# Second edge stage of a two-layer graph network: eight row sets, gather lead falling from seven batches to four, scatter rows written by VectorE into the table GpSimd reads

## The chip, the cores and the metric

One Trainium2 chip, one of its cores. The metric is device time in microseconds (us) of one execution. Engines: TensorE (PE), VectorE (DVE), ScalarE (ACT), GpSimd (POOL), SyncE (SP).

## What is computed

`x` is 50000 x 128, float32; there are 50000 edges (`src`, `dst`), sorted by `dst`, each with a type of three and a type of eight. Two graph layers, each before its own LayerNorm and ReLU:

```
h = relu(layernorm(x))
x = x + L0(h)      # per edge: attention over 8 heads, then segment_sum by src
h = relu(layernorm(x))
hr = einsum('nd,rdo->rno', h, weight)            # 8 relations
msg = hr[edge_type_8, src]
agg = segment_sum(msg, dst, 50000)
x = x + relu(agg + h @ self_loop_weight + bias)
```

The change is in the part that computes `msg` and `agg`.

## The kernel before, in words

The edges are padded to 98 batches (NB) of 512: 128 partitions x 4 (J). Three parts follow one another. Stage one does the attention layer per batch and adds its results into `x1` in HBM with indirect DMAs (`gather`, `scatter`, L493 to L529; GpSimd's program there is written out by hand with no loop). **Stage two**, the subject here, does the relations. The third part goes over all nodes and writes the output.

Stage two, per batch b:

- GpSimd gathers 4 x 128 rows of `x1` into `hg` (L531), by one indirect DMA per 128 rows. Their row numbers come from `g_idx`, into which VectorE copied four columns of the table `gather_idx` (`gather2_rows`, L862). A set of `hg` has four tiles; there are SETS = 4 sets, and the set of batch b is free again when TensorE has turned batch b-4 (`rT_psum`).
- VectorE takes the moments of the rows (`row_moments`, L869), ScalarE their deviation and the normalised rows (`row_deviation`, `row_normalise`), TensorE turns them and multiplies by the eight relation weights (`rel_product`), VectorE and ScalarE mask by the edge's relation and VectorE adds up over relations (`rel_mask`, `rel_add_up`).
- Edges of a batch with the same target are added by TensorE with a 0/1 matrix (`rel_sums`, L1497), and all but the first of them are sent to spare rows. VectorE works that out (`rel_repeats`, L902): 0/1 matrix `same`, counts, `moved`, and the key (L936), a float row number. `rel_scatter_rows` (L938) casts it to the integers `s_idx` or `s_idx_b` once the scatters of two batches before are done.
- ScalarE copies the sums from PSUM to `summed` or `summed_b` (`rel_sums`, L1218), when the scatters that last read that buffer are done.
- GpSimd adds the four tiles into `agg` in HBM by four indirect DMAs (`scatter2`, L544). Before the first and the third it waits until every earlier scatter has landed (`added2`).

The engines run their own programs in order; semaphores order them among each other. GpSimd's order (`body2`, L553) is: two gathers of batch b+4, two scatters of b, two gathers of b+4, two scatters of b. The bodies of the other engines (`rel_body`, L966, L1237, L1511) work on several batches at once. In body b, VectorE takes the moments of b+2 and ScalarE, in this order, does

```
rel_mask(b, u, 0)
rel_mask(b, u, 1)
row_deviation(b + 2, u)
rel_mask(b, u, 2)
rel_turned(b + 1, 1 - u)
rel_sums(b - 1, 1 - u)
rel_mask(b, u, 3)
row_normalise(b + 2, (q + 2) % SETS, u)
```

On VectorE, the stage begins with the rows of batch 0 (`rel_stage`, `rel_repeats`) and the moments of 0 and 1. GpSimd begins it when the last scatter of stage one has landed (`added`).

Of the kernel before, what the change touches and what calls it, by code (L numbers as in the profile page):

```python
# [46 lines left out]
SETS = 4  # L47
# [6 lines left out]
def is_past(b, k):  # L54

    return not isinstance(b, int) or b >= k
# [13 lines left out]
def build(nc, x, src, dst, et3, et8, wqT, bqC, wkT, bkR, wvT, bvC, embT, woT, bo, wrel, wself, bias1, out):  # L70
# [8 lines left out]
    with ctx:  # L79
        def sb(name, shape, dt=F32):  # L80
            return ctx.enter_context(nc.sbuf_tensor(name, shape, dt))
# [62 lines left out]
        g_idx = sb("g_idx", [P, AHEAD * 2 * J], I32)  # L144
# [44 lines left out]
        s_idx = sb("s_idx", [P, J], I32)  # L189
        s_idx_b = sb("s_idx_b", [P, J], I32)  # L190
# [93 lines left out]
        g2idx = sem("g2idx")  # L284
# [26 lines left out]
        sidx2 = sem("sidx2")  # L311
# [34 lines left out]
        r_idx = [s_idx, s_idx_b]  # L346
        r_key = [mx[:, 0:J], den[:, 0:J]]
# [12 lines left out]
        CONSTS = 8  # L360
        ROUNDS = (NB - AHEAD) // AHEAD * AHEAD
# [98 lines left out]
        def _(pool):  # L460
# [70 lines left out]
            def gather2(b, q, j):  # L531
                nc.gpsimd.indirect_dma_start(  # L532
                    hg[:, J * q + j, :], None, x1,
                    bass.IndirectOffsetOnAxis(ap=g_idx[:, J * q + j:J * q + j + 1], axis=0)
                ).then_inc(gathered2[q], 16)

            def gather2_may_start(b):
                now, before = counts(pool, b + 1, b - SETS + 1)
                pool.wait_ge(const_pool, CONSTS)
                pool.wait_ge(g2idx, now)  # L540
                if is_past(b, SETS):
                    pool.wait_ge(rT_psum, before)

            def scatter2(b, u, j):  # L544
                before, = counts(pool, 16 * (J * b + j))
                pool.wait_ge(const_pool, CONSTS)
                if (is_past(b, 1) or j > 1) and j % 2 == 0:
                    pool.wait_ge(added2, before)
                nc.gpsimd.indirect_dma_start(  # L549
                    agg, bass.IndirectOffsetOnAxis(ap=r_idx[u][:, j:j + 1], axis=0),  # L550
                    r_sum[u][:, j, :], None, compute_op=ALU.add).then_inc(added2, 16)

            def body2(b, q):  # L553
                u = q % 2
                if exists(b + SETS):
                    gather2_may_start(b + SETS)
                    gather2(b + SETS, q, 0)
                    gather2(b + SETS, q, 1)
                pool.wait_ge(sum2, b + 1)
                pool.wait_ge(sidx2, b + 1)  # L560
                scatter2(b, u, 0)
                scatter2(b, u, 1)
                if exists(b + SETS):
                    gather2(b + SETS, q, 2)
                    gather2(b + SETS, q, 3)
                scatter2(b, u, 2)
                scatter2(b, u, 3)
# [3 lines left out]
            for b in range(SETS):  # L571
                gather2_may_start(b)
                for j in range(J):
                    gather2(b, b % SETS, j)
            for b in range(SETS):
                body2(b, b)
            with pool.Fori(SETS, NB - 9, SETS) as b:
                for q in range(SETS):
                    body2(b + q, q)
            for b in range(NB - 6, NB):  # L580
                body2(b, b % SETS)
# [6 lines left out]
        def _(dve):  # L588
# [273 lines left out]
            def gather2_rows(b, q):  # L862
                if is_past(b, SETS):
                    dve.wait_ge(gathered2[q], 16 * J * (b // SETS) if isinstance(b, int) else b * 16 - 16 * q)
                nc.vector.tensor_copy(g_idx[:, J * q:J * (q + 1)],
                                      gather_idx[:, bass.ds(b, 1), 0:J].rearrange("p b j -> p (b j)")
                                      ).then_inc(g2idx, 1)

            def row_moments(b, q, v):  # L869
                arrived, biased = counts(dve, b * 16 + 64 - 16 * q, b - 1)  # L870
# [31 lines left out]
            def rel_repeats(b, u):  # L902
# [31 lines left out]
                if is_past(b, 2):  # L934
                    dve.wait_ge(sidx2, b - 1)
                nc.vector.tensor_tensor(r_key[u], moved[:], r_edge[u][:, 0:J], ALU.add).then_inc(key2, 1)  # L936

            def rel_scatter_rows(b, u):  # L938
                dve.wait_ge(key2, b + 1)
                if is_past(b, 2):  # L940
                    dve.wait_ge(added2, 16 * J * (b - 1))
                nc.vector.tensor_copy(r_idx[u][:], r_key[u]).then_inc(sidx2, 1)


# [21 lines left out]
            def rel_body(b, q):  # L966
# [12 lines left out]
                if exists(b + SETS):  # L979
                    gather2_rows(b + SETS, q)  # L980
                if exists(b):
                    rel_add_up(b, u, 1)
                    rel_scatter_rows(b, u)
# [6 lines left out]

            dve.wait_ge(key_kept, NB)
            for v in range(AHEAD):
                dve.wait_ge(gathered[v], 32 * J * len(range(v, NB, AHEAD)))
            for b in range(SETS):
                gather2_rows(b, b)
# [11 lines left out]
            for b in range(NB - 6, NB + 1):  # L1007
                rel_body(b, b % SETS)
# [25 lines left out]
        def _(act):  # L1034
# [230 lines left out]
            for b in range(NB - 6, NB + 1):  # L1265
                rel_body(b, b % SETS)
# [24 lines left out]
        def _(pe):  # L1291
# [241 lines left out]
            for b in range(NB - 6, NB + 1):  # L1533
                rel_body(b, b % SETS)
# [66 lines left out]
```

## Time and profile before

| | us |
|---|---|
| median of three runs | 3493.55 |
| lowest, highest | 3488.05, 3497.69 |
| the profiled execution | 3495.38 |
| its span, first to last instruction | 3493.5 |
| mean granted TensorE clock | 0.953 of full speed |

| engine | busy us | share of the span | instructions |
|---|---|---|---|
| PE | 2824.0 | 81% | 41360 |
| DVE | 2902.3 | 83% | 7825 |
| ACT | 2680.0 | 77% | 6427 |
| POOL | 2580.5 | 74% | 2030 |

Stage two begins at 1926.54 us of the span (its first gather) and its last scatter is issued at 3222.98. How to read the rows below: in a timeline each row is a start, a duration, the engine, the line of the program, the operation with what it writes and reads (`hg<-x,g_idx` is a gather, `agg<-summed,s_idx` a scatter), a count, and in brackets the engine's idle time before it with what ended it. "issue" means nothing that the profile shows was waited for. POOL's busy time of a DMA_INDIRECT is the time in which it writes the descriptors; the transfer lands later. `x<-` and `<-x` stand for the HBM table `x1`.

### The profile page before, as it was taken

Reading aid. Unit: us, or ns where it says so; the run is one execution under the profiler, and the core shown is the slowest. Engines: PE = TensorE matmul, PEld = TensorE weight load, DVE = VectorE, ACT = ScalarE, POOL = GpSimd, SP = SyncE. Lnnn points to the kernel's source line nnn. Section 1 sums busy time; section 2 is a strip of 40 time slices with the busy share of each in tenths; the row PEclk is TensorE's granted clock in tenths of the full one; section 3 lists DMA queues with packets and bytes.
Section 4 is the critical chain, followed back from the end, with each engine's and each line's share of the span. In section 5 each row is a group of like instructions: output and inputs, shape, how many; then the busy total and the mean of one; then the engine's idle time right before and its main releaser. Section 6 shows DMA issues by size and latency. Waiting matters only on the chain. (4 is left out here: it accounts for less than half of the span.)

```text
span 3493.5 us, 112179 instructions
## 1 busy us (share of the span) xinstructions
PE 2824.0 (81%) x41360; PEld 2036.2 (58%) x41360; DVE 2902.3 (83%) x7825; ACT 2680.0 (77%) x6427; POOL 2580.5 (74%) x2030
## 2 busy tenths in 40 slices
PE   3799989888988888888886687787777787776766
PEld 2677777777777777777775344344434444343665
DVE  5688888888888888888874688888888888886998
ACT  3688888888888888888884577777777777775776
POOL 7777777777777777777773678888888888886332
PEclk9899999999999999999997899999999999998788
DMA  7644444444444444444443333333333333333787
GB/s 262 182 85 84 84 85 85 86 86 83 85 84 84 84 84 85 83 82 85 82 81 53 76 41 41 41 41 41 40 41 41 41 41 40 41 41 44 261 296 269
DMA packets 356660, 311.77 MB, mean 89 GB/s; under 512 B 61884, under 2 KB 315601, under 8 KB 355896
## 3 DMA queue, kind: packets, MB, share of 16 engines
q0 software_dynamic: 150528, 128.58, 26.2%
q1 hardware_dynamic: 203054, 180.37, 17.1%
q10 hardware_dynamic: 2954, 1.61, 0.2%
q14 instruction: 100, 0.82, 0.1%
q8 instruction: 24, 0.39, 0.0%
HBM read 156.06 MB, written 128.47 MB: 81 GB/s over the span
## 5 line engine op out<-in xcount | busy, mean ns | idle before, releaser
L499 POOL DMA_INDIRECT hg<-in_x,gather_idx x784 | 816.9, 1042 | 238.9 <-issue 237.0
L1492 PE MATMUL psum<-w_rel,hTs 128*128 128x512 f32 x784 | 408.4, 646 | 143.4 <-DVE own_sc L952 106.9
L532 POOL DMA_INDIRECT hg<-x,g_idx x392 | 391.5, 999 | 129.7 <-issue 129.7
L1492 PE MATMUL psum<-w_rel,hTd 128*128 128x512 f32 x784 | 393.1, 625 | 111.2 <-DVE own_sc L952 84.6
L1132 ACT COPY k_blk<-psum 32x1024 f32<-32x1024 f32 x392 | 393.5, 1004 | 42.5 <-PE psum L1326 34.9
L1119 ACT COPY a_blk<-a_turned 32x1024 f32<-32x1024 f32 x392 | 408.9, 1043 | 9.5
L515 POOL DMA_INDIRECT x<-summed,s_rows x196 | 324.6, 1656 | 104.8 <-issue 51.9
L515 POOL DMA_INDIRECT x<-summed_b,s_rows x196 | 324.3, 1655 | 102.4 <-issue 47.9
L549 POOL DMA_INDIRECT agg<-summed,s_idx x196 | 315.6, 1610 | 77.9 <-issue 56.5
L549 POOL DMA_INDIRECT agg<-summed_b,s_idx_b x196 | 315.0, 1607 | 70.8 <-issue 59.4
L1492 PEld LDWEIGHTS psum<-w_rel,hTs 128*128 128x128 f32 x784 | 139.9, 198 | 332.3 <-DVE own_sc L952 147.2
L1376 PE MATMUL psum<-a_blk,vT 128*32 128x128 f32 x6272 | 196.5, 278 | 139.9 <-issue 139.9
L1492 PEld LDWEIGHTS psum<-w_rel,hTd 128*128 128x128 f32 x784 | 135.2, 192 | 292.1 <-DVE own_sc L952 125.8
L1198 ACT ACTIVATE deviation<-mv,eps_col 128x4 f32<-128x4 f32 x98 | 29.2, 298 | 325.2 <-DVE mv L881 325.2
L1376 PEld LDWEIGHTS psum<-a_blk,vT 128*32 128x32 f32 x6272 | 172.3, 111 | 160.9 <-issue 160.7
L780 DVE TENSOR_TENSOR q_tok<-psum,bq_cols 128x512 f32<-128x512 f32 x196 | 125.9, 684 | 132.2 <-PE psum L1326 121.1
L1326 PE MATMUL psum<-hTd,wk 128*32 128x128 f32 x6272 | 218.3, 281 | 0.0
L1363 PE MATMUL psum<-k_blk,q_tok 128*32 128x128 f32 x6272 | 197.6, 274 | 23.3 <-issue 12.3
L1141 ACT ACTIVATE v_tok<-psum,bv_cols 128x128 f32<-128x128 f32 x784 | 213.5, 384 | 2.9 <-PE psum L1326 0.5
L876 DVE BATCH_NORM_STATS2 stats<-hg 128x6 f32<-128x128 f32 x392 | 85.5, 281 | 152.4 <-issue 128.7
L1411 PE MATMUL psum<-wo,m_dense 128*128 128x128 f32 x784 | 194.6, 331 | 21.1 <-DMA m_dense<-m_strip 21.1
L1326 PE MATMUL psum<-hTd,wv 128*32 128x128 f32 x6272 | 193.2, 274 | 21.3 <-DVE q_tok L780 17.8
(203 smaller groups left out, 7993.8 us busy)
## 6 DMA issues: line engine op xcount, KB each, us to landing
m_dense<-m_strip SPq DMA_DIRECT2D x1568, 32.0 KB
agg<-b_self SPq DMA_DIRECT2D x98, 256.0 KB
x<-in_x SPq DMA_DIRECT2D x20, 1250.0 KB
hg<-in_x,gather_idx POOLq DMA_INDIRECT x784
k_blk<-x SPq DMA_DIRECT2D x28, 448.0 KB, 3.7
a_blk<-x SPq DMA_DIRECT2D x28, 448.0 KB, 3.9
hg<-x,g_idx POOLq DMA_INDIRECT x392, 2.6
own_sc<-agg SPq DMA_DIRECT2D x14, 448.0 KB, 4.6
```

The lines of the kernel that those rows point to most:

```text
L499: nc.gpsimd.indirect_dma_start(hg[:, 2 * J * v + s, :], None, x, bass.IndirectOffsetOnAxis(ap=gather_idx[:, b, s:s + 1], axis=0)).then_inc ...
L515: nc.gpsimd.indirect_dma_start(x1, bass.IndirectOffsetOnAxis(ap=s_rows[:, b, j:j + 1], axis=0), r_sum[b % 2][:, j, :], None, compute_op=AL ...
L532: nc.gpsimd.indirect_dma_start(hg[:, J * q + j, :], None, x1, bass.IndirectOffsetOnAxis(ap=g_idx[:, J * q + j:J * q + j + 1], axis=0)).the ...
L549: nc.gpsimd.indirect_dma_start(agg, bass.IndirectOffsetOnAxis(ap=r_idx[u][:, j:j + 1], axis=0), r_sum[u][:, j, :], None, compute_op=ALU.ad ...
L1119: nc.scalar.copy(a_blk[s, :, c, :], a_turned[s]).then_inc(a_blocked, 1)
L1132: nc.scalar.copy(k_blk[s, :, j, :].rearrange("p n (h e) -> p n h e", h=H), by_head(ps_b[s, :])).then_inc(k_ready, 1)
L1141: last = nc.scalar.activation(by_group(v_tok)[:, :, h], by_head(ps_c[:])[:, :, h], ACT.Identity, bias=bv_cols[:, h:h + 1])
L1326: last = nc.tensor.matmul(dest[DH * s:DH * (s + 1), P * h:P * (h + 1)], w[:, DH * h:DH * (h + 1)], cols(s), start=(bias is None), stop=(bi ...
L1363: last = nc.tensor.matmul(ps_a[TOK * c:TOK * (c + 1), P * (g // 4):P * (g // 4 + 1)], q_tok[:, TOK * g:TOK * (g + 1)], k_blk[:, g].rearran ...
L1376: last = nc.tensor.matmul(ps_b[DH * j:DH * (j + 1), P * g8:P * (g8 + 1)], vT[:, TOK * n:TOK * (n + 1)], a_blk[:, n].rearrange("p c t -> p ...
L1411: nc.tensor.matmul(o, m_dense[:, 0, j, :], wo[:, 0, :], start=True, stop=False)
L1492: last = nc.tensor.matmul(y[:, 512 * a:512 * (a + 1)], r_T[u][:, P * j:P * (j + 1)], w_rel[:, 4 * a:4 * (a + 1), :].rearrange("p r o -> p ...
```

## The change

- SETS goes from 4 to 8, so `hg` holds eight batches; loops of the other engines take eight batches a turn.
- GpSimd reads its gather rows directly from `gather_idx`; `g_idx`, its semaphore and `gather2_rows` go.
- VectorE writes the key directly as integers into row b of the table `s_rows` (which held stage one's scatter rows), and GpSimd reads it from there; `s_idx`, `s_idx_b`, `rel_scatter_rows` and their waits go.
- As `s_rows` is still read by stage one's scatters, VectorE waits at the start of the stage until they have landed.
- GpSimd's program for the stage is written out with no loop. 28 gathers (seven batches) come before the first scatter; then after each two scatters come as many gathers as `gathered2_before` says, two or one.

```diff
--- before.py
+++ after.py
@@ -44,7 +44,7 @@
 TOK = EG * H
 NN = ROWS // (P * NT)
 SPLIT = 3
-SETS = 4
+SETS = 8
 AHEAD = 8
 LN_EXP_SET = 6
 EPS = 1e-5
@@ -141,7 +141,6 @@
         key_bits = sb("key_bits", [P, COLS], I32)
 
 
-        g_idx = sb("g_idx", [P, AHEAD * 2 * J], I32)
         stats = sb("stats", [P, 2 * NT, 6])
         mv = sb("mv", [P, 2 * NT, 2])
         var_e = sb("var_e", [P, 2 * NT])
@@ -186,8 +185,6 @@
         count = sb("count", [P, J])
         moved = sb("moved", [P, J])
         s_rows = sb("s_rows", [P, NB, J], I32)
-        s_idx = sb("s_idx", [P, J], I32)
-        s_idx_b = sb("s_idx_b", [P, J], I32)
         type_hot = sb("type_hot", [TR, J * P], BF16)
         out_e = sb("out_e", [P, J, D])
         summed = sb("summed", [P, J, D])
@@ -281,7 +278,6 @@
         targets_normal = sem("targets_normal")
 
 
-        g2idx = sem("g2idx")
         gathered2 = [sem(f"gathered2_{u}") for u in range(SETS)]
         row_stats = sem("row_stats")
         row_mv = sem("row_mv")
@@ -308,7 +304,6 @@
         count2 = sem("count2")
         moved2 = sem("moved2")
         key2 = sem("key2")
-        sidx2 = sem("sidx2")
         sum2 = sem("sum2")
         sums_set = sem("sums_set")
         added2 = sem("added2")
@@ -343,8 +338,6 @@
         r_sel = [out_e, out_b]
         r_same = [same, same_b]
         r_across = [across, across_b]
-        r_idx = [s_idx, s_idx_b]
-        r_key = [mx[:, 0:J], den[:, 0:J]]
         r_sum = [summed, summed_b]
         r_picked = [own_sc, a_tok, q_tok, v_tok]
 
@@ -358,6 +351,8 @@
         COPIES = 20
         PREP_STEPS = 35
         CONSTS = 8
+        FIRST_GATHERS_2 = 7
+        LAST_LEAD_2 = 4
         ROUNDS = (NB - AHEAD) // AHEAD * AHEAD
 
 
@@ -528,57 +523,41 @@
                 for m in range(gathered_before(n), gathered_before(n + 1)):
                     gather(m)
 
-            def gather2(b, q, j):
+            def gather2(n):
+                b, j = n // J, n % J
+                q = b % SETS
+                if j == 0 and b >= SETS:
+                    pool.wait_ge(rT_psum, b - SETS + 1)
                 nc.gpsimd.indirect_dma_start(
                     hg[:, J * q + j, :], None, x1,
-                    bass.IndirectOffsetOnAxis(ap=g_idx[:, J * q + j:J * q + j + 1], axis=0)
+                    bass.IndirectOffsetOnAxis(ap=gather_idx[:, b, j:j + 1], axis=0)
                 ).then_inc(gathered2[q], 16)
 
-            def gather2_may_start(b):
-                now, before = counts(pool, b + 1, b - SETS + 1)
-                pool.wait_ge(const_pool, CONSTS)
-                pool.wait_ge(g2idx, now)
-                if is_past(b, SETS):
-                    pool.wait_ge(rT_psum, before)
-
-            def scatter2(b, u, j):
-                before, = counts(pool, 16 * (J * b + j))
-                pool.wait_ge(const_pool, CONSTS)
-                if (is_past(b, 1) or j > 1) and j % 2 == 0:
-                    pool.wait_ge(added2, before)
+            def scatter2(n):
+                b, j = n // J, n % J
+                if j == 0:
+                    pool.wait_ge(key2, b + 1)
+                    pool.wait_ge(sum2, b + 1)
+                if n > 0 and j % 2 == 0:
+                    pool.wait_ge(added2, 16 * n)
                 nc.gpsimd.indirect_dma_start(
-                    agg, bass.IndirectOffsetOnAxis(ap=r_idx[u][:, j:j + 1], axis=0),
-                    r_sum[u][:, j, :], None, compute_op=ALU.add).then_inc(added2, 16)
-
-            def body2(b, q):
-                u = q % 2
-                if exists(b + SETS):
-                    gather2_may_start(b + SETS)
-                    gather2(b + SETS, q, 0)
-                    gather2(b + SETS, q, 1)
-                pool.wait_ge(sum2, b + 1)
-                pool.wait_ge(sidx2, b + 1)
-                scatter2(b, u, 0)
-                scatter2(b, u, 1)
-                if exists(b + SETS):
-                    gather2(b + SETS, q, 2)
-                    gather2(b + SETS, q, 3)
-                scatter2(b, u, 2)
-                scatter2(b, u, 3)
+                    agg, bass.IndirectOffsetOnAxis(ap=s_rows[:, b, j:j + 1], axis=0),
+                    r_sum[b % 2][:, j, :], None, compute_op=ALU.add).then_inc(added2, 16)
+
+
+            def gathered2_before(n):
+                first, last = FIRST_GATHERS_2 * J, J * (NB - LAST_LEAD_2) // 2
+                return min(NB * J, first + -(-(NB * J - first) * n // last))
 
             pool.wait_ge(sums_set, 16 * (NB + 1))
             pool.wait_ge(added, 16 * J * NB)
-            for b in range(SETS):
-                gather2_may_start(b)
-                for j in range(J):
-                    gather2(b, b % SETS, j)
-            for b in range(SETS):
-                body2(b, b)
-            with pool.Fori(SETS, NB - 9, SETS) as b:
-                for q in range(SETS):
-                    body2(b + q, q)
-            for b in range(NB - 6, NB):
-                body2(b, b % SETS)
+            for n in range(gathered2_before(0)):
+                gather2(n)
+            for n in range(NB * J // 2):
+                scatter2(2 * n)
+                scatter2(2 * n + 1)
+                for m in range(gathered2_before(n), gathered2_before(n + 1)):
+                    gather2(m)
 
 
             node_scales(third)
@@ -859,15 +838,10 @@
                 body(i, i % AHEAD)
 
 
-            def gather2_rows(b, q):
-                if is_past(b, SETS):
-                    dve.wait_ge(gathered2[q], 16 * J * (b // SETS) if isinstance(b, int) else b * 16 - 16 * q)
-                nc.vector.tensor_copy(g_idx[:, J * q:J * (q + 1)],
-                                      gather_idx[:, bass.ds(b, 1), 0:J].rearrange("p b j -> p (b j)")
-                                      ).then_inc(g2idx, 1)
+            PER2 = 16 * J // SETS
 
             def row_moments(b, q, v):
-                arrived, biased = counts(dve, b * 16 + 64 - 16 * q, b - 1)
+                arrived, biased = counts(dve, b * PER2 + PER2 * (SETS - q), b - 1)
                 dve.wait_ge(const_pool, CONSTS)
                 dve.wait_ge(gathered2[q], arrived)
                 if is_past(b, 2):
@@ -931,17 +905,8 @@
                 nc.vector.scalar_tensor_tensor(moved[:], count[:], 0.0, r_edge[u][:, J:2 * J], ALU.is_gt, ALU.mult
                                                ).then_inc(moved2, 1)
                 dve.wait_ge(moved2, b + 1)
-                if is_past(b, 2):
-                    dve.wait_ge(sidx2, b - 1)
-                nc.vector.tensor_tensor(r_key[u], moved[:], r_edge[u][:, 0:J], ALU.add).then_inc(key2, 1)
-
-            def rel_scatter_rows(b, u):
-                dve.wait_ge(key2, b + 1)
-                if is_past(b, 2):
-                    dve.wait_ge(added2, 16 * J * (b - 1))
-                nc.vector.tensor_copy(r_idx[u][:], r_key[u]).then_inc(sidx2, 1)
-
-
+                nc.vector.tensor_tensor(s_rows[:, bass.ds(b, 1), :].rearrange("p b j -> p (b j)"), moved[:],
+                                        r_edge[u][:, 0:J], ALU.add).then_inc(key2, 1)
 
             def rel_mask(b, u, j):
                 dve.wait_ge(hot2, b + 1)
@@ -976,11 +941,8 @@
                 if exists(b):
                     rel_add_up(b, u, 0)
                     rel_mask(b, u, 2)
-                if exists(b + SETS):
-                    gather2_rows(b + SETS, q)
                 if exists(b):
                     rel_add_up(b, u, 1)
-                    rel_scatter_rows(b, u)
                 if exists(b + 2):
                     row_affine(b + 2, u)
                 if exists(b):
@@ -988,11 +950,10 @@
                 if exists(b + 1):
                     rel_repeats(b + 1, 1 - u)
 
+            dve.wait_ge(added, 16 * J * NB)
             dve.wait_ge(key_kept, NB)
             for v in range(AHEAD):
                 dve.wait_ge(gathered[v], 32 * J * len(range(v, NB, AHEAD)))
-            for b in range(SETS):
-                gather2_rows(b, b)
             rel_stage(0, 0)
             rel_repeats(0, 0)
             row_moments(0, 0, 0)
@@ -1004,7 +965,7 @@
             with dve.Fori(SETS, NB - 9, SETS) as b:
                 for q in range(SETS):
                     rel_body(b + q, q)
-            for b in range(NB - 6, NB + 1):
+            for b in range(NB - 2, NB + 1):
                 rel_body(b, b % SETS)
 
 
@@ -1262,7 +1223,7 @@
             with act.Fori(SETS, NB - 9, SETS) as b:
                 for q in range(SETS):
                     rel_body(b + q, q)
-            for b in range(NB - 6, NB + 1):
+            for b in range(NB - 2, NB + 1):
                 rel_body(b, b % SETS)
 
 
@@ -1530,7 +1491,7 @@
             with pe.Fori(SETS, NB - 9, SETS) as b:
                 for q in range(SETS):
                     rel_body(b + q, q)
-            for b in range(NB - 6, NB + 1):
+            for b in range(NB - 2, NB + 1):
                 rel_body(b, b % SETS)
 
 
```

## Rows read from the trace of the kernel before

**Rows 1.** Groups by line, stage two, 2150 to 3150 us; name, count | busy, mean ns | idle before

```profile
L532 POOL DMA_INDIRECT hg<-x,g_idx x310 | 310.3, 1001 | 94.5 <-issue 94.5
...
L549 POOL DMA_INDIRECT agg<-summed,s_idx x155 | 250.3, 1615 | 47.9 <-issue 45.8 <-PE psum L1471 2.1
```

**Rows 2.** Timeline, POOL, DVE and ACT, one batch in the middle

```profile
2509.32 1.62 POOL L549 DMA_INDIRECT agg<-summed,s_idx  x1 [0.31 <-issue]
...
2513.13 1.02 POOL L532 DMA_INDIRECT hg<-x,g_idx  x1 [0.30 <-issue]
...
2514.46 0.98 POOL L532 DMA_INDIRECT hg<-x,g_idx  x1 [0.30 <-issue]
...
2515.74 1.63 POOL L549 DMA_INDIRECT agg<-summed,s_idx  x1 [0.30 <-issue]
...
2517.04 0.87 DVE L876 BATCH_NORM_STATS2 stats<-hg 128x6 f32<-128x128 f32 x4 [0.88 <-issue]
...
2518.43 0.30 ACT L1198 ACTIVATE deviation<-mv,eps_col 128x4 f32<-128x4 f32 x1 [3.34 <-DVE mv L881]
...
2520.61 0.59 ACT L1222 COPY summed_b<-psum 128x512 f32<-128x512 f32 x1
...
2522.17 1.63 POOL L549 DMA_INDIRECT agg<-summed_b,s_idx_b  x1 [0.30 <-issue]
```

**Rows 3.** Waits of ACT, 2150 to 3150 us: total us, times, longest

```profile
ACT deviation L1198 <- DVE mv L881: 241.3, 77, 4.0
```

**Rows 4.** Timeline, start of stage two, POOL, then DVE, then ACT

```profile
1926.54 1.02 POOL L532 DMA_INDIRECT hg<-x,g_idx  x1 [2.49 <-issue]
...
1945.41 0.95 POOL L532 DMA_INDIRECT hg<-x,g_idx  x1 [0.31 <-issue]
1954.63 0.95 POOL L532 DMA_INDIRECT hg<-x,g_idx  x1 [8.28 <-issue]
...
1965.65 1.61 POOL L549 DMA_INDIRECT agg<-summed,s_idx  x1 [8.82 <-ACT summed L1222]
...
1911.35 0.69 DVE L911 TENSOR_TENSOR same<-psum,edge_f 128x512 f32<-128x512 f32 x1 [11.71 <-PE psum L1384]
...
1914.38 0.16 DVE L936 TENSOR_TENSOR mx<-moved,edge_f 128x4 f32<-128x4 f32 x1
1936.10 0.87 DVE L876 BATCH_NORM_STATS2 stats<-hg 128x6 f32<-128x128 f32 x4 [21.55 <-DMA hg<-x,g_idx]
...
1954.68 0.16 DVE L942 CAST s_idx<-mx 128x4 int32<-128x4 f32 x1
...
1959.18 1.08 DVE L952 TENSOR_TENSOR own_sc<-psum,ex 128x512 f32<-128x512 f32 x1
...
1970.33 1.07 DVE L952 TENSOR_TENSOR own_sc<-psum,cen 128x512 f32<-128x512 f32 x1
...
1964.58 0.61 ACT L1222 COPY summed<-psum 128x512 f32<-128x512 f32 x1
```

**Rows 5.** Timeline, end of stage two, POOL, then ACT

```profile
3173.39 1.63 POOL L549 DMA_INDIRECT agg<-summed_b,s_idx_b  x1 [0.30 <-issue]
...
3179.49 1.57 POOL L549 DMA_INDIRECT agg<-summed,s_idx  x1 [2.59 <-DVE s_idx_b L942]
...
3185.44 1.55 POOL L549 DMA_INDIRECT agg<-summed,s_idx  x1 [2.52 <-DMA agg<-summed,s_idx]
...
3215.14 1.55 POOL L549 DMA_INDIRECT agg<-summed_b,s_idx_b  x1 [2.53 <-DMA agg<-summed,s_idx]
...
3209.28 0.59 ACT L1222 COPY summed_b<-psum 128x512 f32<-128x512 f32 x1 [3.56 <-PE psum L1504]
```

**Rows 6.** The costliest groups of the page, whole span; columns as in rows 1

```profile
L499 POOL DMA_INDIRECT hg<-in_x,gather_idx x784 | 816.9, 1042 | 238.9 <-issue 237.0
...
L532 POOL DMA_INDIRECT hg<-x,g_idx x392 | 391.5, 999 | 129.7 <-issue 129.7
...
L515 POOL DMA_INDIRECT x<-summed,s_rows x196 | 324.6, 1656 | 104.8 <-issue 51.9
...
L549 POOL DMA_INDIRECT agg<-summed,s_idx x196 | 315.6, 1610 | 77.9 <-issue 56.5
```

## The prediction

> **What bounds the kernel now.** Only the second edge stage changes, from about 1926 us to 3226 us of the span, so I read that stage alone. First the groups by line over 1000 us in its middle [rows 1]: GpSimd issues four gathers (1001 ns each) and four scatters (1615 ns) per batch of 512 edges, and the idle time ahead of them is 0.30 us an instruction, of which nothing is a wait for another engine's work except 2.1 us. So GpSimd is never free: (4 x 1.00 + 4 x 1.61 + 8 x 0.30) = 12.84 us a batch. The timeline of the middle shows it as a pattern [rows 2]: two scatters, two gathers, two scatters, each 0.30 us behind the last, and a pair of scatters every 6.42 us (2509.32 to 2515.74, and 2515.74 to 2522.17). I call two scatters a pair; a batch is two pairs, 98 batches are 196 pairs, numbered from 0. VectorE, busy longest by the page, is no bound here: where the stage starts and no scatter holds it back, it takes up a new batch after 11.15 us (own_sc at 1959.18 and 1970.33 [rows 4]). ScalarE waits for VectorE's moments 241.3 us in 77 batches [rows 3], and those wait for a gather.
>
> The same timeline gives the second thing that counts, the way from a gather to a scatter. Batch g's last gather ends at 2515.44 (2514.46 + 0.98). VectorE's stats of it begin at 2517.04, ScalarE's deviation at 2518.43, and only behind that, in ScalarE's order, comes the copy of sums for batch g-3, over at 2521.20 [rows 2]. In the code: in body b ScalarE does row_deviation(b+2) and later rel_sums(b-1), so **the scatter of batch g-3 waits for the gathers of batch g**. That takes 5.76 us from the end of the last gather, and 0.46 us more until the scatter starts (summed over at 1965.19, scatter at 1965.65 [rows 4]): 6.2 us. Today GpSimd has a pair of scatters and two more gathers to do in that time: 0.30 + 3.51 + 2.92 = 6.73 us, of which 3.51 is 2509.32 to 2513.13 less a gap. The margin is 0.5 us.
>
> **The change, part by part.**
>
> *Index tables.* The copies to g_idx and s_idx go, one each a batch, 0.16 us or so of VectorE. VectorE has slack, so this pays nothing. The start shows whether they disturb GpSimd: a cast to s_idx runs at 1954.68 to 1954.84 inside a gather that takes 0.95 us, and the gather at 1945.41 with no cast takes 0.95 as well [rows 4]. I take 0. The page "SBUF — State Buffer" of the Trainium skill, in its table of what each side of the memory can do, warns that a VectorE copy within SBUF can lock GpSimd out while it writes descriptors; by that rule the removed copies could give time back, and it is a rival below.
>
> *VectorE's prologue.* It now stands behind the end of stage one. The rows of batch 0 (same to the key, 1911.35 to 1914.54, 3.2 us [rows 4]) move to about 1926.5 to 1932, the round trip through TensorE among them; the first gathered rows are ready at 1936.10. Hidden, with some 4 us to spare; if that went, each us would be paid once.
>
> *Start.* 28 gathers instead of 16 stand before the first scatter. The first 16 keep a pace of 1.26 us (1926.54 to 1945.41, 15 steps [rows 4]), so 28 end at 1926.54 + 28 x 1.26 = 1961.8. The first scatter needs sums at 1965.19, which hang on VectorE and ScalarE alone. It starts at 1965.65 as before. The idle 8.28 us and 8.82 us of GpSimd [rows 4] are filled with 12 gathers, and that is the change's whole gain: these 12 are missing later, where 12 of the 188 pairs have one gather behind them rather than two.
>
> *What a missing gather gives.* Not its 1.28 us. A pair waits until the previous scatters have landed. In the tail, with no gather between, pairs still stand 5.95 us apart (3179.49 to 3185.44, idle 2.52 before the second, released by DMA [rows 5]). So a pair with one gather costs between 6.42 - 1.28 = 5.14 us and 6.42; nearest is the tail's 5.95: 0.48 gained each. Eleven of them (the twelfth is counted below): -5.3 us (bounds 0 and -14).
>
> *The lead that falls.* After n pairs 28 + ceil(364 n / 188) gathers are issued. Batch g is whole when that reaches 4g + 4, and its first dependent, the scatter of batch g-3, is pair 2g - 6. For g up to 89 at least one pair lies between, as today. For g = 90 that count is reached after pair 173 (28 + ceil(364 x 174 / 188) = 365; 364 are needed), so the last gather of batch 90 stands directly before pair 174, which is the scatter of batch 87 and needs it. The same holds for g = 91 to 97 (pairs 176, 178, ... 188): **eight times GpSimd stands still** with its queue of gathers behind the waiting scatter, and cannot use the time. For the first seven one gather of the next batch stands in between: the pair could start 1.58 us (0.30 + 0.98 + 0.30) after the gather's end and starts 6.2 after it: 4.6 us each, 32.4 us. The eighth: pair 187 takes 3.51, one gather 1.32, then 6.2: 11.05 us to pair 188, where today it is 6.10 (3173.39 to 3179.49 [rows 5]): 4.95 us. The compute between two such stops (11.15 us a batch) fits in their distance of 17 us, so it does not add.
>
> *Tail.* Behind pair 188 the scatters are again 5.95 us apart. The sums of 97 are over at 3209.87 while their scatter starts at 3215.14 [rows 5]; the following sums come 11 us apart against 11.9 of scatters, so the chain of scatters holds. 0.
>
> *Straight code on GpSimd.* The loop becomes 784 DMAs in a row. No row isolates this. Lower bound 0 by the first 16 gathers, which are straight code too and keep 1.26 us. Upper bound by stage one, straight throughout: means 1042 and 1656 against 999 and 1610 [rows 6, 1], so (43 + 46) ns x 392 = 35 us. That stage has SyncE's transfers beside it, and the near row is the one in this stage: 0. The page "Runtime: NRT & Kernel Launch" of the Trainium skill (Instruction fetch mechanics) says that a taken branch may force a fetch while straight code is fetched ahead; by it the sum would be at best lower by what the loop loses, and GpSimd's gaps of 0.305 us on average (94.5 / 310 [rows 1]) leave room for only about 4 us over the stage.
>
> **Sum.** 32.4 + 4.95 - 5.3 = +32 us. The profiled execution took 3495.4 us; 3527.4 then, and as it lies 1.8 us above the median of the three runs, 3525.6: 3526.
>
> **Rivals.**
> - *Faster: the dependent sums are not held.* If ScalarE had the sums of g-3 out before the gather of g landed, no stop would come and only the filled start would count: 3493.6 - 5.3 = 3488, at best 3479. It decides at pair 174: does ScalarE's summed copy come before or after the stats of batch 90? The order in the code and in each batch of the trace speaks against it.
> - *Slower still: straight code stutters as in stage one.* 3526 + 35 = 3561. For it: the means of rows 6. Against it: the unstuttered start.
> - *The removed copies free GpSimd.* If each of the 196 copies of 0.16 us held a DMA up for its whole length, 31 us come back and the sum is 3495, no change. Against it: the gather of 0.95 us with a cast beneath it.
> - *The lead is worth nothing and costs nothing.* If pairs with one gather cost 6.42 and the stops were half as long (3 us from landing to sums): 3511.
>
> **Chances.** The stops: 0.74 (3526, with 3511 in its lower skirt). Stutter on top: 0.11. No stops: 0.07. Copies give it back: 0.05, of which 0.04 within 0.3%. Other: 0.03. A measurement here tells 0.3%, some 10 us, from no change. Faster 0.07, same 0.06, slower 0.87. Range: lower end, 3526 less the 9 us to the other bound of the single-gather pairs and 1 us less at each of eight stops, 3509; upper end most of the stutter, 3555.
>
> **What would show it.** Right: 28 gathers without a gap from 1926 and the first scatter near 1965.6; then pairs 6.4 us apart; near 1965.6 + 174 x 6.42 = 3083 (less 5) a first wait of some 4.6 us before a scatter, released by ScalarE's summed, and seven more, 17 us apart; last scatter near 3255. Wrong: a first scatter well before or after 1965; DMA_INDIRECT means over 1.03 and 1.64 us (stutter); no idle before scatters around 3085 to 3200 (no stops); pairs clearly under 6.3 us in the middle (copies).

## The result, and the profile after

The changed kernel takes 3537.6 us (median; 3531.7 to 3540.1) against 3494.4 us on the same chip: ratio 1.0124, 95% interval 1.011 to 1.0139. **Slower by 43 us**, where 3526 us (3509 to 3555) was forecast. Its profiled execution has a span of 3536.6 us.

The end of stage two shows the main part. Timeline of the changed kernel at pair 174, the scatter of batch 87, GpSimd, VectorE and ScalarE in order of time:

```profile
3082.99 1.01 POOL L531 DMA_INDIRECT hg<-x,gather_idx  x1 [0.30 <-issue]
3084.31 0.97 POOL L531 DMA_INDIRECT hg<-x,gather_idx  x1 [0.30 <-issue]
3085.61 0.87 DVE L850 BATCH_NORM_STATS2 stats<-hg 128x6 f32<-128x128 f32 x4 [5.60 <-issue]
3087.00 0.30 ACT L1159 ACTIVATE deviation<-mv,eps_col 128x4 f32<-128x4 f32 x1 [7.74 <-DVE mv L855]
...
3089.10 0.61 ACT L1183 COPY summed_b<-psum 128x512 f32<-128x512 f32 x1
...
3090.51 1.62 POOL L543 DMA_INDIRECT agg<-summed_b,s_rows  x1 [5.23 <-ACT summed_b L1183]
```

Batch 90's last gather is the one that ends at 3084.00. Its rows reach VectorE at 3085.61, ScalarE has been idle for 7.74 us and can only then go on to the sums of batch 87, and GpSimd has stood still for 5.23 us (0.30 of it is there before every DMA): 6.5 us from the gather's end to the scatter. It is the chain of [rows 2], with nothing left to hide it. Seven more such idle times follow; here the second and the last:

```profile
3108.22 1.62 POOL L543 DMA_INDIRECT agg<-summed,s_rows  x1 [5.17 <-ACT summed L1183]
...
3215.78 1.58 POOL L543 DMA_INDIRECT agg<-summed,s_rows  x1 [6.50 <-ACT summed L1183]
```

Start of the stage, GpSimd: the 28 gathers run through without a gap, and the first scatter starts 41.1 us after the first of them, against 39.1 us in [rows 4].

```profile
1920.71 1.02 POOL L531 DMA_INDIRECT hg<-x,gather_idx  x1 [2.52 <-DMA x<-summed_b,s_rows]
...
1954.52 0.94 POOL L531 DMA_INDIRECT hg<-x,gather_idx  x1 [0.30 <-issue]
1961.85 1.61 POOL L543 DMA_INDIRECT agg<-summed,s_rows  x1 [6.39 <-ACT summed L1183]
```

The groups of the page that answer to [rows 6] (columns as there). The gathers have the same mean as before; the scatters are 17 ns longer on average (1626 for 1609, the mean of both groups), and that is the second part of the loss:

```profile
L531 POOL DMA_INDIRECT hg<-x,gather_idx x392 | 392.6, 1001 | 121.7 <-issue 119.1
...
L543 POOL DMA_INDIRECT agg<-summed,s_rows x196 | 319.3, 1629 | 98.3 <-issue 55.5
L543 POOL DMA_INDIRECT agg<-summed_b,s_rows x196 | 317.9, 1622 | 92.8 <-issue 55.6
```

Taken from the starts of scatters and gathers in the two timelines (us):

| stretch | before | after |
|---|---|---|
| first gather to first scatter | 39.1 | 41.1 |
| pairs 0 to 172 | 1110.4 | 1111.3 |
| pairs 172 to 188 | 103.4 | 142.6 |
| pair 188 to the last scatter | 43.5 | 43.3 |
| first gather to last scatter | 1296.4 | 1338.4 |
| last scatter to the end of the span | 270.5 | 277.5 |

So 42.0 us are lost within the stage. Stage one happened to end 5.8 us earlier and the part over the nodes took 7.0 us longer; e8 deals with that. In pairs 0 to 172 the ten pairs with one gather ought to have gained 5 us, and nothing is left of it. Why is seen in the lengths of the scatters: 18 took 1.97 to 2.12 us rather than 1.6, where 7 took 1.91 to 2.15 before. Timeline of the changed kernel at one of them:

```profile
2581.35 0.68 DVE L894 TENSOR_TENSOR earlier<-same_b,lower 128x512 f32<-128x512 f32 x1
2581.40 2.10 POOL L543 DMA_INDIRECT agg<-summed,s_rows  x1 [0.31 <-issue]
```

and of the kernel before at a scatter of the usual length:

```profile
2511.25 1.57 POOL L549 DMA_INDIRECT agg<-summed,s_idx  x1 [0.30 <-issue]
2511.26 0.72 DVE L920 TENSOR_TENSOR earlier<-same,lower 128x512 f32<-128x512 f32 x1
```

`earlier` is VectorE's product of two tiles in SBUF. Where it starts just ahead of the scatter, the scatter takes 0.5 us more (2.10 for 1.57); where it starts just behind it, it does not. In all 18 it starts 0.03 to 0.18 us ahead. Which of the two it is hangs on a tenth of a microsecond. e3, e5 and e6 test this.

The same trace has a control. `count<-earlier` is as long (0.68 us) and reads one tile in SBUF and not two. Started 0.07 to 0.45 us ahead of a scatter, it leaves it at 1.57 to 1.62 us (21 cases); `earlier` in the same places gives 2.04 on average (19 cases):

```profile
2451.92 0.68 DVE L899 TENSOR_REDUCE count<-earlier 128x4 f32<-128x512 f32 x1
2452.06 1.62 POOL L543 DMA_INDIRECT agg<-summed,s_rows  x1 [0.30 <-issue]
```

Nor are the gathers spared, though their mean hides it: 13 took 1.12 to 1.31 us, all with `earlier` 0.23 to 0.43 us ahead. In the kernel before none took over 1.04.

```profile
2283.11 0.68 DVE L894 TENSOR_TENSOR earlier<-same,lower 128x512 f32<-128x512 f32 x1
2283.34 1.31 POOL L531 DMA_INDIRECT hg<-x,gather_idx  x1 [0.30 <-issue]
```

Added up over a stage (what a scatter that meets the product takes above 1.6 us, and a gather above 1.0), the collision comes to some 3 us before and 11 us in the change.

### The profile page after: what moved, and what is told of

Same layout as the page of the kernel before. It is cut to its first block, busy times and chain, and to the rows that moved or that the text cites. A ratio compares the mean times of both kernels' runs of the same rounds, so it can differ in the third digit from the quotient of the medians.

```text
span 3536.6 us, 110926 instructions
## 1 busy us (share of the span) xinstructions
PE 2829.1 (80%) x41360; PEld 2037.6 (58%) x41360; DVE 2890.5 (82%) x7629; ACT 2678.8 (76%) x6427; POOL 2584.1 (73%) x2030
## 4 chain that ended last, share of the span: by engine, by line
POOL 41%; PE 20%; issue 20%; DMA 8%; DVE 7%; ACT 2%; SPq 1%; DVEq 0%; ACTq 0%; POOLq 0%
POOL agg L543 16%; POOL hg L494 9%; POOL hg L531 8%; POOL x L510 7%; PE psum L1287 7%; PE psum L1324 2%; PE psum L1337 2%; PE psum L1372 2%; DMA x<-summed_b,s_rows 2%; DVE stats L598 1%; PE psum L1386 1%; SPq L390 1%; PE psum L1373 1%; DMA k_blk<-x 1%; DMA agg<-summed_b,s_rows 1%
## 5 line engine op out<-in xcount | busy, mean ns | idle before, releaser
L1453 PE MATMUL psum<-w_rel,hTd 128*128 128x512 f32 x784 | 406.5, 646 | 120.5 <-ACT v_tok L1194 55.3
L531 POOL DMA_INDIRECT hg<-x,gather_idx x392 | 392.6, 1001 | 121.7 <-issue 119.1
L543 POOL DMA_INDIRECT agg<-summed,s_rows x196 | 319.3, 1629 | 98.3 <-issue 55.5
L543 POOL DMA_INDIRECT agg<-summed_b,s_rows x196 | 317.9, 1622 | 92.8 <-issue 55.6
L1453 PEld LDWEIGHTS psum<-w_rel,hTd 128*128 128x128 f32 x784 | 142.9, 202 | 309.8 <-issue 127.9
L472 POOL TENSOR_TENSOR rstd<-var_e,minus_half 128x7 f32<-128x7 f32 x56 | 83.5, 1501 | 175.3 <-DVE var_e L605 170.4
```

The lines of the kernel that those rows point to most:

```text
L531: nc.gpsimd.indirect_dma_start(hg[:, J * q + j, :], None, x1, bass.IndirectOffsetOnAxis(ap=gather_idx[:, b, j:j + 1], axis=0)).then_inc(ga ...
L543: nc.gpsimd.indirect_dma_start(agg, bass.IndirectOffsetOnAxis(ap=s_rows[:, b, j:j + 1], axis=0), r_sum[b % 2][:, j, :], None, compute_op=A ...
L1453: last = nc.tensor.matmul(y[:, 512 * a:512 * (a + 1)], r_T[u][:, P * j:P * (j + 1)], w_rel[:, 4 * a:4 * (a + 1), :].rearrange("p r o -> p ...
```

## The experiments

Ratios are to the kernel before in runs on the same chip.

**e1: the lead ends at five batches.**

```diff
-        LAST_LEAD_2 = 4
+        LAST_LEAD_2 = 5
```

> The changed kernel with the lead ending at five batches and not at four (LAST_LEAD_2 = 5): no gather of a batch stands directly before the scatter that depends on it; at least two pairs of scatters lie between. Theory (the stops cost the time): the eight stops of 4.9 us go, 39 us come back: 3498 us, level with the kernel before. Rival A (straight code on GpSimd, or VectorE's prologue, or loops of eight batches cost the time): stays near 3537. Rival B (the shorter the lead anywhere, the slower, and the stops are only its last part): between, near 3515.

Measured: 3495.2 us, ratio 0.9985 (0.9969 to 1.0002). No idle time before a scatter waits for ScalarE from pair 172 to 188, and that stretch is 101.0 us (142.6 in the change). Here is pair 174:

```profile
3076.12 1.59 POOL L543 DMA_INDIRECT agg<-summed,s_rows  x1 [0.30 <-issue]
```

One constant undoes the loss: the rivals that put it on straight code, prologue or loops fall, and so does one by which every shortening of the lead costs (this one falls from seven to five).

**e2: constant lead of seven.**

```diff
-        LAST_LEAD_2 = 4
+        LAST_LEAD_2 = 7
```

> The changed kernel with a constant lead of seven batches (LAST_LEAD_2 = 7): two gathers behind each of the first 182 pairs of scatters, none behind the last 14. Theory: as with a lead of five, 3497 us, since GpSimd issues without a gap in both and the pairs without a gather (14 for 8 and the 8 with one) give half a us each in both. A longer lead is worth nothing beyond having no stop. Rival (a gather landing earlier is worth something, less waiting of VectorE): 5 to 10 us faster than with a lead of five.

Measured: 3492.6 us, ratio 0.9981 (0.9964 to 0.9998). First gather to last scatter is 1294.9 us, e1 has 1292.3. Once no gather stands directly before its scatter, a longer lead is worth nothing that these runs can tell; the interval against the kernel before ends just under 1. The two profiles are not free of the collision: it comes to some 9 us in e1 and 7 us in e2, there mostly under gathers (29 of 1.10 to 1.49 us).

**e4: ScalarE's sums ahead of the deviation.**

```diff
             rel_mask(b, u, 1)
+            rel_sums(b - 1, 1 - u)
             row_deviation(b + 2, u)
             rel_mask(b, u, 2)
             rel_turned(b + 1, 1 - u)
-            rel_sums(b - 1, 1 - u)
```

> The changed kernel, lead falling to four as in it, but ScalarE copies the sums of batch b-1 ahead of the deviation of batch b+2, so that the scatter of g-3 no longer waits for the gather of g. Theory: the stops at the end go (no idle of 5 us before scatters from 3085 us on), some 39 us come back, less what ScalarE loses by waiting for TensorE's sums earlier in its body (0 to 1 us a batch where it becomes the bound, so 3498 to 3560). What decides is whether the eight idle times of over 5 us before a scatter are gone, not the total. Rival (the gather itself blocks the queue, whatever ScalarE's order): the eight idle times stay at 5 us.

Measured: 3510.2 us, ratio 1.0028 (1.0012 to 1.0044). The eight idle times of over 5 us at pairs 174 to 188 are gone: 0.6 us are left of the first, 1.4 to 3.0 of the others, and the stretch from pair 172 to 188 takes 115.5 us (142.6 in the change, 101.0 in e1). One new idle time of 6.35 us, also ended by ScalarE's `summed_b`, stands at pair 190, where no gather is left to issue. GpSimd, VectorE and ScalarE at the second, pair 176:

```profile
3083.47 0.87 DVE L850 BATCH_NORM_STATS2 stats<-hg 128x6 f32<-128x128 f32 x4 [1.66 <-issue]
3084.71 0.59 ACT L1183 COPY summed<-psum 128x512 f32<-128x512 f32 x1 [2.73 <-PE psum L1465]
3085.19 0.30 ACT L1159 ACTIVATE deviation<-mv,eps_col 128x4 f32<-128x4 f32 x1
...
3086.09 1.62 POOL L543 DMA_INDIRECT agg<-summed,s_rows  x1 [2.94 <-ACT summed L1183]
```

The copy of sums now stands before the deviation and waits 2.73 us for TensorE's sums and no more for VectorE's moments. Gathers, their order and their number are those of the change, so the rival (the gather itself blocks) falls: it was ScalarE's order that tied a scatter to a gather three batches on, which accounts for 27 of the 41.6 us between the change and e1 in that stretch. That a rest stays is what I would expect from the tie of each body to the one before it, whose deviation still waits for a gather; this was not tested by itself, nor was the idle time at pair 190.

**e7: a larger dose, a constant lead of four.**

```diff
-        FIRST_GATHERS_2 = 7
+        FIRST_GATHERS_2 = 4
```

> The changed kernel with a constant lead of four (FIRST_GATHERS_2 = 4): each of 94 batches has its last gather directly before the scatter that depends on it, where the change has eight. Theory of the stops: period of two pairs 18.4 us for 12.85 in nearly all batches, 94 x 5.6 = 525 us more than the kernel before, 4020 us, and VectorE waiting for gathers. Rival (stops come only where the tail's scatters are dense, or compute catches up): near 3550.

Measured: 4088.2 us, ratio 1.166 (1.1632 to 1.1687). The stop comes in every batch. GpSimd in the middle:

```profile
2503.91 0.98 POOL L531 DMA_INDIRECT hg<-x,gather_idx  x1 [0.30 <-issue]
2511.43 1.63 POOL L543 DMA_INDIRECT agg<-summed_b,s_rows  x1 [6.54 <-ACT summed_b L1183]
...
2522.99 0.98 POOL L531 DMA_INDIRECT hg<-x,gather_idx  x1 [0.30 <-issue]
2530.46 1.62 POOL L543 DMA_INDIRECT agg<-summed,s_rows  x1 [6.49 <-ACT summed L1183]
```

A batch takes 19.03 us (2511.43 to 2530.46) and not 12.84: 6.2 us x 94 = 582 us, as measured (4088 less 3506). I had 18.4 us a batch; from the gather's end to the scatter it is 6.5 us and not 6.2, and the rest lies in the twelve us of issuing between. TensorE's granted clock fell too, to 0.79 from 2000 to 3700 us, where the kernel before has 0.96 from 2000 to 3200 us; what that adds to the 6.5 us was not separated. The kernel before has the same lead of four: it puts two scatters between a batch's last gather and the scatter that needs it, and of the two orders that half batch is the difference.

**e3: only the order of GpSimd undone.** All else of the change stays.

```diff
-            for n in range(gathered2_before(0)):
+            for n in range(4 * J):
                 gather2(n)
             for n in range(NB * J // 2):
+                for m in (2 * n, 2 * n + 1):
+                    if m + 4 * J < NB * J:
+                        gather2(m + 4 * J)
                 scatter2(2 * n)
                 scatter2(2 * n + 1)
-                for m in range(gathered2_before(n), gathered2_before(n + 1)):
-                    gather2(m)
```

> The changed kernel with the order of the kernel before on GpSimd (16 gathers, then two gathers of batch b+4, two scatters of b, two and two): all else of the change stays (eight sets, index tables read directly, straight code, prologue behind stage one). Theory: within 0.3% of the kernel before, 3494 to 3500 us, a few us over it if the scatters that take 2.0 us for 1.6 in the profile after come with the straight code. Rival (the other parts cost): at or over 3510. Rival (removed copies free GpSimd): 3480 or less.

Measured: 3529.7 us, ratio 1.0078 (1.0057 to 1.0098). **This contradicts the theory**, and falls to the rival (the other parts cost, 3510 or more): with none of the eight stops the kernel is 27 us slower than before (0.0078 x 3498). 74 scatters take about 2.0 us, each the second scatter of its batch, 31 us over 1.6 in all. Two rows of it:

```profile
2509.25 0.69 DVE L895 TENSOR_TENSOR earlier<-same_b,lower 128x512 f32<-128x512 f32 x1
2509.34 2.06 POOL L543 DMA_INDIRECT agg<-summed_b,s_rows  x1 [0.30 <-issue]
```

In all 74, `earlier` starts 0.00 to 0.28 us before the scatter. Of the other second scatters (22 that could be matched) 20 have it start with them or up to 0.25 us behind. In the kernel before it started 0.0 to 0.25 us behind in nearly all. The copy to g_idx and the cast to s_idx, which the change removes, stood ahead of `earlier` on VectorE. From its moments of a batch to `earlier` VectorE takes 7.06 us in the kernel before and 6.91 in e3 (medians): the product comes 0.15 us sooner, and as GpSimd has its old order and VectorE waits for the gather, the meeting repeats in most batches. No run removed the copies and nothing else, so that they account for all 0.15 us is read from the order of the instructions and not tested alone.

**e5: e3 with the product behind `pair_count`.**

```diff
-            dve.wait_ge(same2, b + 1)
-            nc.vector.tensor_tensor(earlier[:], r_same[u][:], lower...
             dve.wait_ge(across2, b + 1)
             nc.vector.tensor_reduce(pair_count[:], r_across[u][:], AX.X, ALU.add).then_inc(pair_counted, 1)
+            dve.wait_ge(same2, b + 1)
+            nc.vector.tensor_tensor(earlier[:], r_same[u][:], lower...
```

> The kernel of e3 (changed kernel, order of before on GpSimd; 3529.7 us) with one VectorE instruction 0.33 us later: the product earlier = same x lower is made after pair_count and not before it. VectorE does the same work. In the profiles every second scatter of a batch that took 2.0 us for 1.6 had this product start 0.00 to 0.28 us before it, and those of 1.6 had it start after them, in the kernel before as in e3. Theory (the product, with two operands in SBUF, holds GpSimd up when it starts first; taking out the two index copies moved it from behind the scatter to ahead of it): the 2.0 us scatters go, 32 us come back, 3497 us. Rival A (straight code or the table reads make the scatters slow): stays at 3530. Rival B (a later product only moves the collision to another DMA): between.

Measured: 3503.7 us beside 3506.0 for the kernel before, ratio 1.0000 (0.9989 to 1.0011). From the moments to `earlier` it is 7.37 us now (6.91 in e3). No scatter of 2.0 us is left, the longest takes 1.65:

```profile
2500.92 1.57 POOL L543 DMA_INDIRECT agg<-summed,s_rows  x1 [0.31 <-issue]
2501.22 0.68 DVE L897 TENSOR_TENSOR earlier<-same,lower 128x512 f32<-128x512 f32 x1
```

The same work in another order gives back all of e3's loss. That settles straight code and table reads too, as far as such an interval can: with eight sets, direct tables and no loop this kernel is level with the one before.

**e6: the kernel before with the product sooner.**

```diff
-                if exists(b + SETS):
-                    gather2_rows(b + SETS, q)
...
                 if exists(b + 1):
                     rel_repeats(b + 1, 1 - u)
+                if exists(b + SETS):
+                    gather2_rows(b + SETS, q)
```

and in `rel_repeats` the instruction that writes `hot` stands behind `earlier`, not first.

> The kernel before, unchanged but for the place of two short VectorE instructions: hot (0.1 us net) and the copy to g_idx (0.06 us net) stand behind the product earlier and not ahead of it, so that the product starts some 0.16 us sooner. The work is the same. Theory of the collision: the product now starts ahead of the scatter in most batches, most of the 98 take 0.43 us more, 20 to 40 us slower, 3515 to 3535 us. Rival (the collision is no cause, only a mark of something in the changed kernel): 3497, as before.

Measured: 3538.9 us, ratio 1.0089 (1.0072 to 1.0105). 75 scatters of 1.86 to 2.13 us, none of the change in it; from the moments to `earlier` it is 6.89 us:

```profile
2498.58 0.68 DVE L916 TENSOR_TENSOR earlier<-same,lower 128x512 f32<-128x512 f32 x1
2498.74 1.96 POOL L549 DMA_INDIRECT agg<-summed,s_idx  x1 [0.30 <-issue]
```

So the meeting is a cause and not a mark of the change: it can be put into the old kernel and taken out of the new.

**e8: the kernel before once more.**

> The kernel before once more, for its profile on this chip: where does its third part (from the last scatter to the end) stand, 270.5 us in the first profile, against 277.5 in the profile of the changed kernel and 281 to 290 in those of e1 to e4? Theory: the code of that part is the same, and its length moves with the chip and the run: 275 to 290 here too. Rival (the change lengthens it): 270 again.

Measured: 3500.7 us. Its last scatter starts at 3212.22 of a span of 3498.9, so the part over the nodes took 286.7 us. The same code had 270.5 in the first profile; the 7.0 us of the change are within what that part moves by itself.

**e10: the change with the product later.** The edit of e5 on the changed kernel.

> The changed kernel with nothing but the product earlier behind pair_count; the stops stay. In its profile 17 or 18 scatters took 2.0 us, so the collision's share is 17 x 0.43 = 7 us. Theory: the ratio to the kernel before falls from 1.0124 to 1.010, eight stops of 4.9 us less 5 us of gain. Rival (the collision is worth as much here as in e3): 30 us less, ratio 1.004.

Measured: 3527.9 us, ratio 1.0082 (1.0067 to 1.0096). First gather to last scatter is 1327.8 us, 10.6 less than in the change; pairs 0 to 172 take 1105.0 (6.3 less). Five scatters take 1.84 us or more where 18 did (the product 0.15 to 0.32 us ahead of each, now mostly of first scatters), and four more, with the product 0.42 to 0.45 us ahead, take 1.73 to 1.76: the longer ago the product began, the less it costs. Gathers are still met (ten of 1.13 to 1.47 us), and in all the collision comes to some 5 us for 11 in the change. The eight stops stand (141.3 us from pair 172 to 188). What the later product gives back is thus some 6 us in the profile; the ratios give 15 us (0.0042 x 3495), with intervals of some 5 us either way on each, more than the 7 us expected. The difference is not explained.

**e9: no stops, the product later, start filled with 32 gathers.** FIRST_GATHERS_2 = 8, LAST_LEAD_2 = 5, and the edit of e5.

> Both causes taken out of the changed kernel and the start filled further: FIRST_GATHERS_2 = 8, LAST_LEAD_2 = 5, and VectorE's product earlier behind pair_count. Theory: no stop, no 2.0 us scatters, 32 gathers ahead of the first scatter (40 us, as long as GpSimd is idle there), 12 pairs with one gather and 10 with none, 0.5 to 0.9 us each against 6.42: some 5 to 8 us under the kernel before, ratio 0.998, the most this order can give as GpSimd's 1258 us of descriptors stay. Rival (a longer lead pays by itself): 15 us or more under it.

Measured: 3496.3 us beside 3498.8, ratio 0.9993 (0.998 to 1.0006); the stage from first gather to last scatter is 1292.2 us, 4 us under before. But only the stops are out, not the collision. With GpSimd's order changed, the later product meets other instructions: seven scatters of 1.88 to 2.08 us, twelve more of 1.70 to 1.84, and 13 gathers of 1.16 to 1.50 us, some 10 us in all, against 3 before. The expectation "no 2.0 us scatters" thus failed, and what this order would give with no collision was not measured; as an estimate by that sum, at most some 10 us, 0.3%, lie in it. No version clearly beats the kernel before.

## Why the prediction came out as it did, step by step

- *GpSimd never free, 12.84 us a batch; VectorE's and ScalarE's slack.* Held: e1, e2, e5 and e9 are all within 0.2% of the kernel before, whatever lead they have.
- *Eight stops for batches 90 to 97.* Held in number, place and cause. The stretch from pair 172 to 188 grew by 39.1 us, forecast 36.9 (32.4 + 4.95 - 0.48). A stop pair measured 11.4 us (mean of the first seven), 5.0 over 6.42, forecast 4.6: the chain takes 6.5 us and not 6.2. e1, e4 and e7 show it from three sides.
- *A missing gather gives 0.48 us.* The pairs with one gather take 5.83 us on average (5.48 to 6.14, ten of them before pair 172), 0.59 gained each: right size. In e1 4.1 us of it are left on the stage, with 6 us more of the collision than before beside it.
- *Index tables: VectorE has slack, so this pays nothing and I take 0.* **This step failed.** I weighed whether the copies themselves disturb GpSimd, and not what moves when they go. Under the order of before, `earlier` came 0.15 us sooner and just ahead of a scatter in 74 batches, which cost 27 us (e3, e5). In the change it came just ahead of 18 scatters and 13 gathers, and putting it later gave 6 us back in the profile (e10); there GpSimd's new order moves the meetings as well, and the two were not separated. The rival built on the removed copies had the sign wrong: they gave GpSimd nothing back.
- *The page cited there, against the traces.* "SBUF — State Buffer" of the Trainium skill (SBUF: two separate sides) says that VectorE, in an operation with two inputs in SBUF and only against a GpSimd operation that reads SBUF, shares a port pair with GpSimd as an exclusive lock, and that whichever starts first has it for the whole instruction while the other blocks. Where the product starts first the traces agree: `earlier` ahead by 0.09 us lengthens the scatter from 1.58 to 2.06 us, about what is left of the product's 0.69. Where GpSimd starts first they show no blocking: in the kernel before, `earlier` starts inside a scatter 90 times and takes 0.68 us on average, as long as outside one. The same page (Who interferes with whom) tells of a probe in which `tensor_copy` stalled a DMA and `tensor_tensor` did not, and infers that writing descriptors needs only the write side of the pair. Here the two came out the other way: the product is a tensor_tensor and lengthens the issue, and no gather under one of the small copies (128x4) took over 1.02 us. The measurement decides. I had used the page only for VectorE's copies.
- *Straight code 0.* Held (e5). But the sign I named for it, scatter means over 1.64 us, would have misled: in e3 they were 1.67 and 1.69 from the collision alone.
- *Start: first scatter as before.* 2.0 us later relative to the first gather. TensorE's first twelve products, begun at 1940.03, took 8.20 us at a granted clock of 0.65, where they took 6.98 at 0.76 in the kernel before and 6.96 at 0.76 in e1. Not tested; e1, with the same start, has 39.2 us, so it is no fixed cost of the change.
- *VectorE's prologue hidden.* Held: its key is written at 1924.42 of the changed kernel's span, and VectorE then waits 6.06 us more for the first gather.
- *Tail 0.* Held (43.3 for 43.5).

Within the stage, then: 32 forecast, 42.0 measured; 2.2 more from the stops' size, about 6 in the stretch of the failed step, 2.0 from the start that e1 does not repeat. The range held the result; it had no term for those 6 us.

## What to carry to other kernels

When an engine issues producers and consumers in one fixed order, count for each consumer how many other instructions lie between it and the last producer that it depends on, through every engine's own order, and compare that with the measured time of the chain; a lead in batches hides the half batch that decides. And where the bound engine shares something with another, a cheap instruction taken out of the engine with slack is not free: it shifts what is behind it, and in a loop locked to the bound engine the new meeting comes in every round. Where the timing of the two is tied, put the instruction that holds the shared thing where it starts behind the bound engine's (e5); where it drifts, as in e9 and e10, that only moves the meetings to other instructions. Look at the length of single instructions, since a mean can hide a cost (the gathers here) and tells nothing of its cause.

## What the runs showed of the hardware that was not expected

A product of 128 x 512 float32 with both inputs in SBUF (0.68 us) that starts up to 0.29 us ahead of a GpSimd indirect scatter lengthens its issue from 1.58 to 1.9 to 2.1 us (74 cases in e3, 75 in e6), and one that starts behind it leaves it alone (the few exceptions lie within 0.02 us of the same start). The cost falls with the lead, 1.73 to 1.76 us at 0.42 to 0.45 us ahead (e10), and nothing is left of it from 0.6 us on. A gather's issue is lengthened in the same way, from 1.0 to as much as 1.50 us (e9). A reduction of the same length with one input in SBUF leaves the scatter alone (21 cases in the change). One such meeting in three of four batches made 0.8 to 0.9% of the whole kernel. The part over the nodes took 270.5 to 286.7 us in two profiles of the same program.
